# Zero rows of the expert tiles: eight tiles to a transfer, one transfer to a batch

## What was changed

The tiles of `xs` are taken in 17 groups of eight (`FILLS`). A group is written by one transfer of 1 MB, whose source is the one zero tile, read eight times by a step of zero. Group `b` is written in batch `b`, in the second pair (`p == 1`), behind that pair's third swap; the last group is written in the third pair of the last batch. The end of the phase waits for the 17 transfers.

```diff
+FILLS = 8
...
+        xs_groups = xs.rearrange("(g n p) c -> g p n c", p=P, n=FILLS)
+
+        def tiles_of(groups, b):
+            return groups[b] if isinstance(b, int) else groups[bass.ds(b, 1)].rearrange("g p n c -> (g p) n c")
...
+            def fill(rows):
+                sp.dma_start(rows, filler[:].unsqueeze(1).broadcast_to([P, FILLS, C])).then_inc(xs_filled, 16)
+
...
                     swap_next(2)
-                    if first:
-
-                        sp.wait_ge(filler_ready, 1)
-                        for n in range(p * TILES // NP, (p + 1) * TILES // NP):
-                            sp.dma_start(xs[n * P:(n + 1) * P, :], filler[:]).then_inc(xs_filled, 16)
+                    if p == 1:
+                        if first:
+
+                            sp.wait_ge(filler_ready, 1)
+                        fill(tiles_of(xs_groups, b))
+                    if p == 2 and last:
+                        fill(xs_groups[B])
...
-            sp.wait_ge(xs_filled, 16 * TILES)
+            sp.wait_ge(xs_filled, 16 * (TILES // FILLS))
```

## What the kernel has to compute

```python
x = x + layernorm(attention(layernorm(x)))            # x: 16 x 512 x 256, 8 heads, 4 kv heads, D = 128, causal, rope
x = x + layernorm(ffn(layernorm(x)))

def ffn(x):                                           # 8192 tokens of 256
    shared = silu(x @ w1.T) * (x @ w2.T) @ w3.T       # hidden 1024
    scores = sigmoid(x @ router_w.T)                  # 8 experts
    _, top_idx = top_k(scores + expert_bias, 2)
    gates = scores * one_hot(top_idx).sum(-2)
    h1, h2 = split(einsum('td,ehd->teh', x, w12))     # each expert has hidden 256
    return shared + einsum('teh,edh->td', silu(h1) * h2 * gates[..., None], w3)
```

## Where the time went without the edit

| what | value |
|---|---|
| device time, median of 3 runs | 2447.71 us (2446.22 to 2450.04) |
| the profiled execution's own time | 2446.93 us |
| its span in the trace | 2445.4 us |
| TensorE (PE) busy | 2253.8 us, 92% of the span |
| VectorE, ScalarE, GpSimd busy | 58%, 59%, 39% |
| granted TensorE clock, mean | 0.974 of full speed |
| `expert_rows<-filler` transfers | 136 of 128 KB, 1.9 us from issue to landing |
| `wq_in<-rope_s` (the swaps) | 384 of 128 KB, 2.4 us |
| `x_in` loads, `xn` stores | 16 each of 512 KB, 3.9 and 3.5 us |

### One profiled run, no edit

One profiled execution on the slowest core, in us unless ns is written; L12 is line 12 of the kernel. 1 busy time (PEld: TensorE's weight loads), 2 busy tenths in 40 slices (PEclk: granted clock), 3 DMA queues, 4 the chain that ended last, 5 costly groups with the idle time before them and its releaser, 6 DMA issues. The chain is left out here.

```text
span 2445.4 us, 46810 instructions
## 1 busy us (share of the span) xinstructions
PE 2253.8 (92%) x13826; PEld 1932.1 (79%) x13827; DVE 1430.2 (58%) x3456; ACT 1444.1 (59%) x3613; POOL 944.8 (39%) x987
## 2 busy tenths in 40 slices
PE   5779999999999999999999859699999999899996
PEld 4668888888888888888888747588878888788885
DVE  5457777677677767776766637433334444356664
ACT  4557777777777777777777733333345555444443
POOL 3234444444444444444443300666400000166673
PEclk9889999999999999999999979999999999999998
DMA  5632222222222222222222221644233333345553
GB/s 158 218 114 74 54 59 64 73 56 56 69 73 56 56 73 59 58 59 74 54 56 61 52 89 35 207 159 148 82 100 103 103 103 103 115 126 144 136 154 76
DMA packets 180645, 226.45 MB, mean 93 GB/s; under 512 B 20081, under 2 KB 141426, under 8 KB 180594
## 3 DMA queue, kind: packets, MB, share of 16 engines
q1 hardware_dynamic: 157554, 175.45, 25.5%
q0 software_dynamic: 23040, 50.35, 7.9%
HBM read 89.93 MB, written 85.46 MB: 72 GB/s over the span
## 5 line engine op out<-in xcount | busy, mean ns | idle before, releaser
L871 POOL TENSOR_TENSOR kq<-roped,kq 128x512 fp32r<-128x512 f32 x192 | 247.4, 1289 | 383.3 <-ACT kq L491 383.3
L985 PE MATMUL sh_h_ps<-sh_xT,shared_w_split 128*128 128x512 f32 x1536 | 381.5, 399 | 6.3 <-DVE sh_xT L1043 6.0
L865 POOL TENSOR_TENSOR roped<-rope_c,wq_in 128x512 f32<-128x512 f32 x192 | 248.0, 1292 | 279.2 <-DMA wq_in<-rope_s 228.3
L343 PE MATMUL s_ps<-kq 128*128 128x512 f32 (+3 forms) x1536 | 328.7, 337 | 28.0 <-POOL kq L871 28.0
L985 PEld LDWEIGHTS sh_h_ps<-sh_xT,shared_w_split 128*128 128x128 f32 x1536 | 286.5, 192 | 68.2 <-issue 6.7
L659 DVE TENSOR_TENSOR pT<-t_ps,pT 128x512 fp32r<-128x512 f32 (+3 forms) x512 | 230.5, 481 | 152.5 <-ACT pT L491 151.5
L498 ACT ACTIVATE probs<-s_ps,neg_max 128x512 f32<-128x512 f32 (+3 forms) x512 | 268.3, 533 | 85.9 <-DVE neg_max L665 83.4
L369 PEld LDWEIGHTS o_ps<-pT,v_split 128*128 128x128 f32 x1536 | 245.2, 190 | 53.1 <-DVE pT L659 17.3
L343 PEld LDWEIGHTS s_ps<-kq 128*128 128x128 f32 x1536 | 240.0, 193 | 52.5 <-issue 37.2
L369 PE MATMUL o_ps<-pT,v_split 128*128 128x512 f32 (+3 forms) x1536 | 269.4, 324 | 4.4 <-DVE pT L659 2.4
L491 ACT ACTIVATE pT<-t_ps 128x512 fp32r<-128x512 f32 (+3 forms) x512 | 202.0, 435 | 110.5 <-PE t_ps L355 108.9
(11 more groups left out here) (158 smaller groups left out, 3810.2 us busy)
## 6 DMA issues: line engine op xcount, KB each, us to landing
wq_in<-rope_s SPq DMA_DIRECT2D x384, 128.0 KB, 2.4
expert_rows<-filler SPq DMA_DIRECT2D x136, 128.0 KB, 1.9
e_x<-expert_rows SPq DMA_DIRECT2D x136, 128.0 KB, 2.0
expert_results<-e_y SPq DMA_DIRECT2D x136, 128.0 KB, 1.7
x_in<-_attn_hidden_states_dram SPq DMA_DIRECT2D x16, 512.0 KB, 3.9
x_res<-_attn_hidden_states_dram SPq DMA_DIRECT2D x16, 512.0 KB, 5.5
out_dram<-yn SPq DMA_DIRECT2D x16, 512.0 KB, 3.5
xn<-wkv_in SPq DMA_DIRECT2D x16, 512.0 KB, 3.5
```

What stands on the lines that cost most here:

```text
L343: pe.matmul(bank[:, c0:c0 + keys], kq[:, p % 2, 1 + h, a, i * P:(i + 1) * P], kq[:, p % 2, 0, c, 0:keys], start=(n == 0), stop=False)
L865: pool.tensor_tensor(roped[:, r, :], rope_c[:, r, :], rope_swapped[:, r, :], ALU.add).then_inc(rope_sum, 1)
L871: pool.tensor_tensor(kq[:, parity, j, LO, :], roped[:, r, :], kq[:, parity, j, HI, :].bitcast(F32), ALU.subtract).then_inc(kq_lo, 1)
L985: mm = pe.matmul(bank[:], w[:, a, k, m * P:(m + 1) * P], xT[:, c, k, :], start=(n == 0), stop=(n == 3 * KC - 1))
```

## Measured

Faster: a run takes 1.2% less time than it did.

With the change the kernel takes 2417.1 us, median (2415.4 to 2422.4), against 2448.9 us before in the same comparison; the ratio is 0.9875, with a 95% interval of 0.9856 to 0.9894. The profiled execution has a span of 2414.2 us, against 2445.4 us.

The account below looks back on a forecast made before the run. TensorE was taken to set the pace in steady attention batches, but to starve in the first. The sum was 2447.7 - 22 (gain) + 2 (cost of what moved) = 2427.7 us; predicted 2427 us, range 2417 to 2438 us.

Parts of the forecast that it names:

- The cause: First attention batch: 34 zero transfers behind each pair's third swap delay the next pair's swaps; GpSimd's sum waits 45.4 us, starving TensorE.
- the queue: First batch, SyncE: the next pair's swaps stand behind 34 zero transfers; the change leaves one transfer of 1 MB there.
- The loss of about 30 us: TensorE, 60 to 160 us: 447 matmuls take 69.6 us at the steady rate, so this stretch lost about 30 us.
- the allowance of 8 us: First batch: fewer stages to overlap, so an estimated 8 of the 30 us doesn't come back; gain 22 us.
- The cost of what moved: One transfer in each of the other fifteen batches, one more in the last: 0 to 0.3 us a batch, 2 us in all.
- the 4.4 us: Large transfer behind the third swap: 1 MB at 237 GB/s takes about 4.4 us, through before the next swap.
- The way to the other side: Large transfer holds the next swap; TensorE loses 2 us in each of 16 batches, 32 us, giving 2458 us; slower: chance 0.04.

## Looking back

### Why the prediction was nearly right, and which term was off

**The cause was read rightly.** The prediction said that in the first batch SyncE puts 34 zero transfers behind each pair's third swap, so that the next pair's swaps, GpSimd's sums and then TensorE come late. The cause of the measured gain is SyncE's issue time: 34 issues took 17.2 us (0.51 us each) in program order ahead of swaps that were due; in the third pair the first swap was issued 9.7 us after its product was ready. With only the issues put back, 34 a pair at 16 KB each, the kernel took 2445.2 us, 0.9995 of before, with a DMA share of just 0.27 from 60 to 160 us; with only the spreading kept, eight small transfers a batch, it took 2416.5 us, the same as the change. So the spreading is enough for the whole gain: 17 us of issues in one piece don't fit the roughly 8 us that SyncE has between two pairs' swaps, while 0.6 us, or 4 us, do. The merging into one large transfer gained nothing measurable once they were spread. The prediction's path had one step less than the traces show: the late sum held ScalarE, which in its program order then came late with the transposed scores of the running pair, and for these TensorE waited 24.9 us between 60 and 160 us before and 0.3 us after.

**What the prediction left open: issues or bytes.** It named the queue and not which of the two. When all 17 large transfers stood in the first batch, the kernel took 2429.2 us, 0.9928 of before (2446.4 us beside it). So fewer issues alone, with the bytes left in one place, bring back 17 us, and the bytes in one place cost some 12 us against the change. In part these are again issues, since four large ones held SyncE for 6.9 us, and in part swaps behind the zeros, which landed in 6.2 to 7.1 us instead of 2.3; the two parts were not separated.

**The loss of about 30 us was sized rightly.** It was worked out from TensorE's instructions between 60 and 160 us against the steady rate. It took 447 of them, a sum over five slices in which those across a border count twice; in one piece there are 438, and the loss is 100 - 438 / 6.42 = 31.8 us. The first attention output came 178.1 - 145.2 = 32.9 us earlier.

**The step that failed is the allowance of 8 us.** The prediction held back 8 of the 30 us, because the first batch has fewer stages to overlap, and put the gain at 22 us. After the change TensorE did 631 instructions in the 100 us from 60 us on, against 642 in a steady stretch of the kernel before: 11 / 6.42 = 1.7 us, not 8; and as nine steady stretches of that kernel hold 624 to 650, even the 1.7 us are not resolved from nothing. No row of the trace before had stood for the allowance. With 1.7 us in its place the sum is 2447.7 - 28 + 2 = 2421.7 us, where 2417.1 us was measured. Of the 4.6 us that are left, 2 to 3 us are the loss, 31.8 to 32.9 us instead of 30; for the rest no cause is shown. The forecast of 2427 us was 10 us too high. The time came out 0.1 us inside the range of 2417 to 2438 us, and with single runs from 2415.4 to 2422.4 us that it fell inside is luck.

**The cost of what moved was sized about rightly.** The prediction gave the large transfer 4.4 us and a cost of 2 us over all batches. It landed in 4.6 us, median, and the next swap was issued 8.4 us after it. TensorE's waits for GpSimd's keys and queries were 5.8 us in 400 us, against 5.0 before, and those for the transposed scores 3.0 us, against 2.7. From the first to the last attention output the kernel after took 3.9 us longer than before, that with eight small transfers a batch 1.5 us (1244.3 us), and the one with a large transfer a batch and 34 of 16 KB a pair in the first batch 0.2 us (1243.0 us). A cost of 0 to 0.25 us a batch is what these can bear; it isn't resolved further. But the rate behind the 4.4 us, 237 GB/s, was misread as the queue's: it was set by SyncE's issue pace, 128 KB every 0.5 us, and large transfers in a row ran at about 345 GB/s.

**The way to the other side did not happen.** It supposed that the large transfer holds the next swap in every batch, for 32 us in all. The large transfer landed in 4.6 us, median, and the next swap was issued 8.4 us after it.

The Trainium skill's page DMA: Bandwidth & Descriptors, in its section Rules for kernel authors, tells to coalesce many small transfers into one large one. Here eight transfers of 128 KB and one of 1 MB gave the same time, 2416.5 and 2417.1 us, since neither filled the gap. Where the zeros stayed in the first batch, the trace agrees: 17 transfers of 1 MB instead of 136 of 128 KB took 2429.2 instead of 2446.4 us. The same page, in its section Issuing engines are not separate DMA queues, says that issuing from several engines saves only the sequencer's time to start a transfer, since all run on the same 16 DMA engines. The run with the zeros on ScalarE's queue agrees as to the engines (swaps issued while the zeros moved landed in 5.6 to 6.2 instead of 2.3 us) and shows who pays for the sequencer's time: ScalarE, 4.5 to 8.1 us a pair, and the kernel took 2446.9 us.

### What to carry to other kernels

An engine's program order is a queue also for its DMA issues: count the issues that stand ahead of a transfer that others wait for (here about 0.5 us each, from 16 KB to 1 MB, and more with large ones in flight), and compare with the gap until that transfer is due. Work with a late deadline, such as zeroing a buffer for a later phase, is best given out in pieces that fit such gaps, one to each iteration; here, once it fitted, merging the pieces was worth nothing more. And when a bad stretch is measured against a steady one, an allowance that no row bears out is best left out of the sum or put into the range.

### What the runs showed of the hardware that was not expected

An issue on SyncE took 0.50 us for a transfer of 16 KB, 0.51 us for 128 KB and 0.4 to 0.6 us for 1 MB with little ahead of it. With large transfers still in flight it took longer: four issues of 1 MB held SyncE for 6.9 us, three more behind one held ScalarE for 5.2 us, and a swap issued behind them took 1.3 instead of 0.46 us. The rate that a row of transfers of 128 KB reached, 255 GB/s, was the issue pace; large ones reached about 345 GB/s. While these moved, a swap of 128 KB landed in 5.6 to 7.1 us instead of 2.3, on the same queue and on another.
